# Basis matrices of a relational graph layer loaded as one transfer per tile, with the contraction order of the relation weights changed to fit

**Trace summary.** One profiled execution on the slowest core, in us unless ns is written; L12 is line 12 of the kernel. 1 busy time (PEld: TensorE's weight loads), 2 busy tenths in 40 slices (PEclk: granted clock), 3 DMA queues, 4 the chain that ended last, 5 costly groups with the idle time before them and its releaser, 6 DMA issues.

```text
span 2202.8 us, 36206 instructions
## 1 busy us (share of the span) xinstructions
PE 2127.8 (97%) x13612; PEld 1856.7 (84%) x13612; DVE 1584.8 (72%) x3353; ACT 1110.3 (50%) x1808; POOL 660.7 (30%) x439
## 2 busy tenths in 40 slices
PE   3899989999999999999999999999999999999998
PEld 1465679899988989998898999899899988878877
DVE  9999996577887557778656778864777886345433
ACT  6166653477743357773335776333677543332321
POOL 5000000266641036654104666300566620000000
PEclk9999989999999999999999999999999999999999
DMA  9997973110132021023002004111110531063044
GB/s 249 297 289 240 270 228 110 56 47 24 31 103 77 12 62 41 24 77 105 30 21 69 24 24 124 58 32 33 55 35 13 152 78 40 15 122 46 1 84 102
DMA packets 139274, 192.64 MB, mean 87 GB/s; under 512 B 61955, under 2 KB 62387, under 8 KB 139107
## 3 DMA queue, kind: packets, MB, share of 16 engines
q1 hardware_dynamic: 135136, 183.57, 31.0%
q10 hardware_dynamic: 3971, 6.79, 1.0%
HBM read 158.21 MB, written 32.07 MB: 86 GB/s over the span
## 4 chain that ended last, share of the span: by engine, by line
PE 81%; DVE 10%; issue 2%; ACT 2%; POOL 1%; DMA 1%; SPq 1%; DVEq 1%; ACTq 0%; POOLq 0%
PE PS L1143 11%; PE PS L1105 11%; PE PS L1124 8%; PE PS L1008 6%; PE PS L1010 6%; PE PS L1009 6%; PE PS L998 5%; PE PS L994 5%; PE PS L995 5%; PE PS L1268 4%; PE PS L1279 4%; PE PS L915 4%; PE PS L866 2%; PE PS L927 2%; PE PS L934 1%
## 5 line engine op out<-in xcount | busy, mean ns | idle before, releaser
L819 POOL TENSOR_SCALAR prob<-prob,inv_den 125x1000 f32<-125x1000 f32 x160 | 444.3, 2777 | 0.0
L2037 DVE CUSTOM_DVE_ANT_0 prob<-PS,sbias 125x1254 f32<-125x1254 f32 x160 | 233.6, 1460 | 56.6 <-issue 56.6
L807 POOL TENSOR_TENSOR rstd<-var_eps,neg_half 125x2 f32<-125x2 f32 x45 | 48.7, 1082 | 699.7 <-DVE var_eps L1672 699.2
L2056 DVE TENSOR_TENSOR pT_lo<-PS,pT_hi 125x1000 fp32r<-125x1000 f32 x160 | 191.9, 1200 | 81.5 <-ACT pT_hi L1520 80.5
L1143 PE MATMUL PS<-pT_hi,v_hi 125*128 125x250 f32 (+1 forms) x800 | 236.0, 295 | 0.0
L1143 PE MATMUL PS<-pT_lo,v_hi 125*128 125x250 f32 (+1 forms) x800 | 223.7, 280 | 0.0
L1143 PE MATMUL PS<-pT_hi,v_lo 125*128 125x250 f32 (+1 forms) x800 | 222.7, 278 | 0.0
L1503 ACT ACTIVATE prob<-prob,neg_max 125x1250 f32<-125x1250 f32 x160 | 214.8, 1343 | 0.0
L1518 ACT ACTIVATE pT_hi<-PS 125x1000 fp32r<-125x1000 f32 x160 | 161.9, 1012 | 85.4 <-PE PS L1124 84.3
L1124 PE MATMUL PS<-ident,prob 125*125 125x125 f32 (+1 forms) x1600 | 200.7, 272 | 3.1 <-POOL prob L819 2.0
L1124 PEld LDWEIGHTS PS<-ident,prob 125*125 125x125 f32 (+1 forms) x1600 | 190.1, 179 | 8.2 <-issue 3.7
(11 more groups left out here) (321 smaller groups left out, 5657.4 us busy)
## 6 DMA issues: line engine op xcount, KB each, us to landing
basis_t<-in_L_gnn_basis_dram SPq DMA_DIRECT2D x320, 192.0 KB, 7.6
sbias<-score_bias SPq DMA_DIRECT2D x40, 548.6 KB
adj<-adj SPq DMA_DIRECT2D x20, 546.9 KB
w_lo_raw<-in_L_gnn_m_w_dram SPq DMA_DIRECT2D x8, 1024.0 KB, 8.5
score_bias<-biases SPq DMA_DIRECT2D x10, 548.6 KB
adj<-count SPq DMA_DIRECT2D x10, 546.9 KB
xc<-x_lat SPq DMA_DIRECT2D x12, 448.0 KB
x_first<-x_lat SPq DMA_DIRECT2D x10, 448.0 KB
```

Of the source, the lines that this page charges most:

```text
L819: pool.tensor_scalar(prob[u % 3][:, 0:SPLIT], prob[u % 3][:, 0:SPLIT], inv_den[0:T, u % 4:u % 4 + 1], None, ALU.mult)\
L2037: v.tensor_tensor_reduce(prob[u % 3][:].rearrange("p (j s) -> p j s", j=3), PS[0:T, 0:3, 0:SB], sbias[p % 2][a][:].rearrange("p (j s) -> p ...
L2056: v.tensor_tensor(pT_lo[i % 2][0:T, 0:8, n].rearrange("p (b c) t -> p b c t", b=2), PS[0:T, b:b + 2, 0:4 * T].rearrange("p b (c t) -> p b ...
```

**Starting point.**

- median of 3 runs: 2205.66 us (2203.72 to 2207.11)
- the profiled execution: 2204.61 us, span 2202.8 us
- mean granted clock of TensorE: 0.994
- TensorE busy: 2127.8 us, 97% of the span
- TensorE weight loads: 1856.7 us, 84%
- VectorE busy: 1584.8 us, 72%
- ScalarE, GpSimd busy: 1110.3 us (50%), 660.7 us (30%)
- basis transfers: 320 of 192 KB, 7.6 us from issue to landing (median)

**Reference program.**

```python
# R = 2 relations, B = 30 bases, H = 512; basis is (30, 512, 512) float32, 31.5 MB per layer
def rgcn_gate_layer(x, row, col, edge_type, basis, att, gate_w, root, bias):
    w = jnp.einsum('rb,bio->rio', att, basis)
    x_j = x[col]
    msgs = []
    for r in range(2):
        gate = jax.nn.sigmoid(x_j @ gate_w[r, :, 0])
        msgs.append(gate[:, None] * x_j @ w[r])
    msg = jnp.where((edge_type == 0)[:, None], msgs[0], msgs[1])
    agg = jax.ops.segment_sum(msg, row, num_segments=x.shape[0])
    return agg + x @ root + bias
h = relu(rgcn_gate_layer(x, ..., basis1, att1, ...))
out = rgcn_gate_layer(h, ..., basis2, att2, ...)
```

**Patch.** A basis tile is loaded by one transfer in which each partition gets four consecutive rows of a basis matrix (8 KB in one piece) in place of four transfers in which partition (i, b) gets rows i, 16 + i, 32 + i and 48 + i of the group of 64. TensorE waits for 16 in place of 64 on the semaphore. Column chunk c of the product then holds the rows 4i + c, so the weights are contracted in the order (p c): partition p of chunk c is feature 4p + c. `load_r` reads the root weights in that order (8 KB in one piece per partition) and the relation weights by four transfers, and the node transposes take every fourth column.

```diff
--- before.py
+++ after.py
@@ -527,10 +527,11 @@
 
             def load_r(l, n):
                 if n == R:
-                    rows = (root1, root2)[l].rearrange("(c p) d -> p c d", p=128)
+                    sp.dma_start(wr_raw[n][:], (root1, root2)[l].rearrange("(p c) d -> p c d", c=4)).then_inc(rel_in[n], 64)
                 else:
-                    rows = rel_w[l, :, :, :].rearrange("k (m r) d -> r (k m) d", r=R)[n].rearrange("(c p) d -> p c d", p=128)
-                sp.dma_start(wr_raw[n][:], rows).then_inc(rel_in[n], 16)
+                    for c in range(4):
+                        rows = rel_w[l, :, :, :].rearrange("k (c i r) d -> r c k i d", c=4, r=R)[n][c]
+                        sp.dma_start(wr_raw[n][:, c, :], rows).then_inc(rel_in[n], 16)
 
             def load_input(p):
                 for r0, r1 in ROWS:
@@ -573,9 +574,8 @@
                 if n >= RING:
                     sp.wait_ge(basis_used, n - RING + 1)
                 rows = (basis1, basis2)[l].rearrange("(b g) a d -> g b a d", g=NBG)[g][:, GR * k:GR * (k + 1), :]
-                for j in range(4):
-                    sp.dma_start(basis_t[n % RING][:, j, :], rows[:, GROUP_I * j:GROUP_I * (j + 1), :].rearrange("b i d -> i b d"))\
-                        .then_inc(basis_in[n % RING], 16)
+                sp.dma_start(basis_t[n % RING][:].rearrange("p j d -> p (j d)"), rows.rearrange("b (i j) d -> i b (j d)", j=4))\
+                    .then_inc(basis_in[n % RING], 16)
 
             for l, att in enumerate((att1, att2)):
                 for r in range(R):
@@ -861,7 +861,7 @@
                     n, g = divmod(load, NBG)
                     if g == 0 and n >= 2:
                         pe.wait_ge(basis_out, n - 1)
-                    pe.wait_ge(basis_in[load % RING], 64 * (load // RING + 1))
+                    pe.wait_ge(basis_in[load % RING], 16 * (load // RING + 1))
                     for j in range(4):
                         mm = pe.matmul(PS[32 * j:32 * (j + 1), 6 + n % 2, :],
                                        att_z[n // (NW // 2)][:, g, :, :].rearrange("p i r -> p (i r)"),
@@ -1025,7 +1025,7 @@
                 if n:
                     pe.wait_ge(r_hT_lo, 2 * n - 1 + a)
                 for c in range(4):
-                    g = pe.transpose(PS[:, TURN_BANK + a, T * c:T * (c + 1)], self_term[:, 2 * p + a, 128 * c:128 * (c + 1)],
+                    g = pe.transpose(PS[:, TURN_BANK + a, T * c:T * (c + 1)], self_term[:, 2 * p + a, c:D:4],
                                      ident[0:T, 0:T])
                 g.then_inc(r_hT_ps, 1)
 
@@ -1293,7 +1293,7 @@
 
             def r_high(l, n):
 
-                act.wait_ge(rel_in[n], 16 * (l + 1))
+                act.wait_ge(rel_in[n], 64 * (l + 1))
                 act.activation(wr_hi[n][:], wr_raw[n][:], ACT.Copy).then_inc(w_hi_done.sem, 1)
 
             for p in range(NP):
```

**Forecast.** VectorE was taken to bound the first 290 us, with nearly full DMA engines hidden by the six-buffer ring. Quicker transfers gave 1.5 us, strided transposes and relation weights 0: 2205.7 - 1.5 = 2204.2 us, between 2199.5 and 2209.5.

**After the run.** Change in run time: +0.55%.

| | before | after |
|---|---|---|
| median | 2204.52 us (6 runs, 2203.02 to 2207.11) | 2217.18 us (6 runs, 2213.18 to 2221.21) |
| the profiled execution, its span | 2204.61 us, 2202.8 us | 2214.28 us, 2212.5 us |
| last basis matmul starts | 289.8 us | 299.6 us |
| basis transfers, median from issue to landing | 320 of 192 KB, 7.6 us | 80 of 768 KB, 14.5 us |

The ratio is 1.0055, 95% interval 1.0044 to 1.0066: slower by about 12 us. The forecast was 2204.2 us, between 2199.5 and 2209.5. The profiled execution after is 2.9 us faster than the median, so the two profiles show 9.7 us of the loss. The two times to landing in the last row are of unlike things, a quarter of a tile before and a whole tile after; TensorE waited for the whole tile in both kernels.

The account below looks back on a forecast made before the run.

Parts of the forecast that it names:

- VectorE sets the pace, and the ring hides the full DMA engines: First 290 us: VectorE busy 44.76 of 45 us in a sort stretch; six buffers leave TensorE waiting only 2.7 us.
- Larger pieces may make the transfers quicker, which would win 1.5 us: Basis stage: packets four times as large may cut VectorE's 3.0 us idle behind TensorE by about half, 1.5 us.
- 240 issues on SyncE are saved, and none ended a wait of VectorE: Basis loads: 240 of 320 SyncE issues of about 0.6 us go, 144 us in all, none ending a VectorE wait.
- The strided node transposes cost 0, at worst 11 us: Relation stage: 80 transposes with 16-byte stride; the 141 ns weight load stays covered by a 270 ns matmul, 0.
- The named way to a slower kernel: Node transposes: fp32 stride doubles the 141 ns weight load, uncovered on saturated TensorE, 11 us, 2217 us; slower by over 0.2%: 0.15.
- The relation weights in four transfers cost 0: Relation weights: four transfers instead of one, well ahead of a ScalarE that did not wait for them, 0.

**Why the prediction was wrong.**

**The cause of the measured time.** The changed kernel took 2217.18 us and the one before 2204.52 us (ratio 1.0055, 1.0044 to 1.0066). With a tile loaded in pieces of 8 KB the 16 DMA engines, full in both kernels, moved less than with pieces of 2 KB (from 85 to 145 us 260 GB/s against 293 and 292; the queue of the basis tiles alone, from 85 to 110 us, 241 against 271), in a stage that asked for 282 GB/s of basis at its densest, the sort of the edges. The ring of six tiles ran dry, TensorE waited for tiles (its weight loads 13.5 us in place of 2.7), and VectorE, which sets the pace, waited for TensorE: 14.3 us in place of 3.0. Between 85 and 145 us it did 11.3 us less work than before, and the last basis matmul started 9.8 us later. Three runs carry this. With the tile cut into four transfers of 2 KB pieces again and all else as changed, the kernel took 2205.3 us (1.0008, 0.9997 to 1.0019). With half of the basis bytes left out and the pieces still of 8 KB, it took 2203.65 us (0.9995, 0.9985 to 1.0005). With three transfers of 256 KB for a tile and the pieces still of 8 KB, it took 2212.8 us (1.0034, 1.0021 to 1.0047), so most of the loss goes with the pieces and not with the single large transfer.

**"VectorE sets the pace, and the ring hides the full DMA engines": right for the kernel before, and the step that failed.** The prediction read 2.7 us of waiting for tiles as room. But the DMA engines were full (shares of 1.05 and 1.06 from 40 to 145 us), the basis queue delivered 271 GB/s (85 to 110 us) against the 282 of the sort, and a basis transfer stood on the chain that ended last for 9.52 us, from 99.30 us on; in the changed kernel such transfers stand there for 42 us. The prediction asked what a quicker transfer could bring, 1.5 us, and never what a slower one would cost, so that term was put at nothing; it measured about 12 us. A bottleneck that is only just hidden shows few waits, yet passes on most of what it loses.

**"Larger pieces may make the transfers quicker, which would win 1.5 us": wrong.** From 145 to 215 us, moved bytes over busy share: pieces of 4 KB in two transfers gave 253 GB/s, and the kernel took 2210.94 us (1.0027); pieces of 8 KB in three transfers of 256 KB gave 255 GB/s and 2212.8 us (1.0034); one transfer of 768 KB gave 259 GB/s and 2217.18 us (1.0055). The kernel before had 294. The Trainium skill has the rule, in "DMA: Bandwidth & Descriptors", section "Bandwidth": "Batch DMAs to ≥1 MiB for ≥75% of peak", stated beside times of transfers issued from GpSimd. Neither form reaches 1 MiB here, and going towards it did not help: with the engines full, 80 transfers of 768 KB moved 260 GB/s where 320 of 192 KB moved 293 and 292 (the pieces grew from 2 to 8 KB with them). With six tiles queued the smaller ones already kept all engines busy.

**"240 issues on SyncE are saved, and none ended a wait of VectorE": right.** SyncE was the less pressed for it (it waited 211.8 us for free buffers, and 49.4 us before), and nothing came of it.

**"The strided node transposes cost 0, at worst 11 us": the size was off, slightly.** The weight load went from 141 to 212 ns, half as long again, and the strided f16 loads at 148 ns had been no guide to it. Under the matmul it is covered except for 13 ns (270 to 283 ns); 80 of them are 1.0 us, and the stretch from the first to the last transpose took 251.8 us in place of 250.3. The named way to a slower kernel was thus the wrong one, although its time, 2217 us, happens to be the measured one.

**"The relation weights in four transfers cost 0": nothing speaks against it.** ScalarE waited for them neither before nor after.

**A side effect that was not foreseen and explains at most a small part.** The last tile of x, on ScalarE's queue, landed some 4 us later beside the 8 KB pieces, and the first basis matmul started at 36.3 us in place of 32.1. With the start brought to 33.7 us the kernel still took 2216.05 us (1.0063, 1.0046 to 1.0079), and with half of the bytes it started at 36.1 us and nothing was lost. By the intervals a gain of some 3 us from the earlier start isn't excluded.

**What stays open.** Why pieces of 4 and 8 KB move more slowly with all engines at work is not explained. Cutting the tile so that only half of the engines were used moved 342 GB/s per full share (178 / 0.52), which points to a limit that the engines share and not to the pace of one; which limit was not found. The single large transfer may add to the loss (2217.18 against 2212.8 us with three), but the intervals just overlap. And among the three ways to cut the tile in pieces over 2 KB with all engines in use the times run against the rates (253, 255, 259 GB/s for 2210.94, 2212.8, 2217.18 us), so the rate does not explain the last few us. The test that keeps pieces of 2 KB in one transfer of 768 KB has no result.

**What to carry to other kernels.**

Where the DMA share stands near 1, work out what the stage needs in bytes per microsecond and compare it with what full engines deliver on the queue that carries it, before reading small waits as room; the ring only hides the difference for as long as it lasts. Fewer and larger transfers help where issues or latency bind, and a deep queue of 2 KB pieces may already be the faster form, so measure the bytes moved by both in a stretch where the engines are full. When a transfer is split, keep its leading dimensions multiples of 16 on both sides.

**What the runs showed of the hardware.**

- Sixteen full engines on this pattern (six bases 5 MiB apart, rows in order) moved 283 to 293 GB/s with 2 KB pieces (shares of 1.06) and 252 to 274 with pieces of 4 and 8 KB (1.02 and 1.03), from 85 to 145 us in six profiles.
- A transfer of 48 partitions led by 8 source rows kept the DMA share at 0.52 and the kernel 5.2% slower; led by 16 rows, with 32 partitions, the share was 1.02.
- A float32 weight load of 125 x 128 with a stride of four elements took 212 ns, contiguous 141 ns; the matmul beside it took 283 and 270 ns.
- TensorE's granted clock was 0.80 from 85 to 110 us in the changed kernel, a mean of its two levels of 1.2 and 2.4 GHz, and 1.00 before; TensorE had waited for tiles there. With half the bytes it was 1.00.
